# First attention: values projected in their own batch, opening block reordered, and one joint block in front of the second attention

### What does this kernel compute?

```python
# first attention, for each of the 16 batch elements
qh = split_heads(layernorm(x) @ wq + bq)      # 16 heads of 16
kh = split_heads(ctx @ wk + bk)               # 1601 keys
vh = split_heads(ctx @ wv + bv)
x = x + join(softmax(qh @ kh.T / 4) @ vh) @ wo + bo
# second attention, all 1024 tokens against 1024 keys
qh, kh, vh = split(layernorm(x) @ Wq), split(context @ Wk), split(context @ Wv)   # 8 heads of 128
sim = qh @ kh.T * 128 ** -0.5
mean = sim.mean(-1, keepdims=True)
x = x + join(softmax((sim - mean) * 1.5 + mean) @ vh) @ Wout + bout
```

### What does the change do?

In the opening block, the first context is loaded in four column pieces, the eight key units come first, one of them ahead of the transposes, then the shared unit, two value units and the transposes of the shared part; the query units have almost no projections between them, and half of the query loads are issued by ScalarE's queue. In the main block, value units 2 to 6 of a batch element are projected in that batch element's own pairs, and value units 0 and 1 in the one before it. The next context but one is loaded after the fourth key copy, and the shared part is stored after the eighth. The blocks of output projection and norm, and the six units of head 0, become one `joint_block`, which takes a list `early` of units that need no normalised rows.

```diff
-    odd_units = [("shared", 0)] + [("values", i) for i in range(V_UNITS)]
-    units = [unit for i in range(K_UNITS) for unit in (("keys", i), odd_units[i])] + [("turn", 0)]
+    first_units = [("keys", i) for i in range(K_UNITS)] + [("shared", 0), ("values", 0), ("values", 1), ("turn", 0)]
+    odd_slots = [(0, ("values", i)) for i in range(2, V_UNITS)] + [(1, ("shared", 0)), (1, ("values", 0)), (1, ("values", 1))]
+    slots = [slot for i in range(K_UNITS) for slot in ((1, ("keys", i)), odd_slots[i])] + [(1, ("turn", 0))]
...
+    def slots_of(b):
+        if b == 0:
+            return [slots[1], slots[0]] + slots[2:]
+        return slots if b < BATCH - 1 else [slot for slot in slots if slot[0] == 0]
...
-                    load_q(sp, 0, 0)
+                    load_q(sp, 0, 0, range(0, COPIES // 2))
                     sp.wait_ge(keys_split, CHUNKS_PER_GROUP)
...
+                    pe.wait_ge(keys_loaded, 32)
+                    pe.wait_ge(bank_ready, 1)
+                    project_first(0)
                     pe.wait_ge(ident_loaded, 16)
...
+                        if t == TILES // 2 - 1:
+                            project_first(1)
                     pe.wait_ge(query_loaded, 32)
                     for i, (m, half) in enumerate(q_units):
+                        if i == CHUNKS:
+                            project_first(2)
...
-                        project_first(EARLY + i)
-                    for u in range(EARLY + len(q_units), U):
+                    for u in range(3, FIRST_UNITS):
                         project_first(u)
...
+                    act.wait_ge(zeros_ready, 4)
+                    act.wait_ge(query_stored, 16 * 2 * len(q_units))
+                    load_q(act, 0, 0, range(COPIES // 2, COPIES))
...
                         stack_keys(sp, n)
-                        if n == GROUP_PAIRS - 1:
-                            store_shared(sp, b + 1)
+                        if n == GROUP_PAIRS - 1 and ctx_left:
+                            sp.wait_ge(projection_done, order_of(b, ("values", V_UNITS - 1)) + 1)
+                            load_ctx(sp, b + 2, parity)
+                    store_shared(sp, b + 1)
                     if q_left:
                         load_q(sp, b + 2, parity)
-                    if ctx_left:
-                        sp.wait_ge(projection_done, U * (b + 2))
-                        load_ctx(sp, b + 3, 1 - parity)
                     store_values(sp, b + 1, 1 - parity)
...
-                        if not last:
-                            project(pe, b + 1, 1 - parity, 2 * n, projected[:, 0], U * (b + 1) + 2 * n)
+                        fill(b, 2 * n, last)
...
-        add_projection(core, f"{layer}_out", heads_t, CHUNKS, wo, x)
...
-                norm_block(core, "wide_norm", x, xn, xn_t, True, moments_ready=True, loads=[(ctx[:], dram["L0_attn_ctx_t"])] + [
...
+                joint_block(core, "wide_joint", core.cross_heads_t, CHUNKS, core.cross_wo, xn, xn_t, loads=[(ctx[:], dram["L0_attn_ctx_t"])] + [
+                    (tile[h][:], dram[f"L0_attn_{n}"][h]) for h in range(2) for tile, n in ((w_k, "wk"), (w_v, "wv"), (w_q, "wq"))],
+                    task_loads=4, early=[keys_unit(0), keys_unit(1), values_unit(0), values_unit(1)],
+                    tasks=[queries_task(half) for half in range(HALVES)], turn_after=1)
...
-                for u in range(U):
-                    project(0, 0, u)
                 over_heads(head)
```

In `joint_block` TensorE runs:

```diff
+                if early:
+                    pe.wait_ge(tasks_loaded, 16 * task_loads)
+                    for j in range(CHUNKS):
+                        run_early(j)
                 turn(0)
-                pe.wait_ge(tasks_loaded, 16 * task_loads)
+                if early:
+                    run_early(CHUNKS)
+                else:
+                    pe.wait_ge(tasks_loaded, 16 * task_loads)
                 for i in range(turn_after):
                     run_task(i)
+                if early:
+                    run_early(CHUNKS + 1)
+                    pe.wait_ge(early_moved, len(early))
                 turn(1)
```

More of the change, by code:

```diff
@@ L329, in _, with run_early @@
                     last.then_inc(row_done, 1)
+                def run_early(j):
+                    if j >= CHUNKS:
+                        pe.wait_ge(early_moved, j - CHUNKS + 1)
+                    for lhs_t, rhs, place, start, stop in early[j][0]:
+                        last = nc.tensor.matmul(early_bank(j)[:, place], lhs_t, rhs, start=start, stop=stop)
+                    last.then_inc(early_ready, 1)
+                if early:
+                    pe.wait_ge(tasks_loaded, 16 * task_loads)
+                    for j in range(CHUNKS):
+                        run_early(j)
                 turn(0)
-                pe.wait_ge(tasks_loaded, 16 * task_loads)
+                if early:
+                    run_early(CHUNKS)
+                else:
+                    pe.wait_ge(tasks_loaded, 16 * task_loads)
                 for i in range(turn_after):
                     run_task(i)
+                if early:
+                    run_early(CHUNKS + 1)
+                    pe.wait_ge(early_moved, len(early))
                 turn(1)
@@ L411, in run_moves, with move_early @@
                             move(unit(i), None).then_inc(moved["act"], 1)
+                def move_early(j):
+                    act.wait_ge(early_ready, j + 1)
+                    early[j][1](early_bank(j)).then_inc(early_moved, 1)
                 for i in range(rounds):
                     root(i, 0)
+                if early:
+                    for j in range(CHUNKS):
+                        move_early(j)
                 move_turned(0)
+                if early:
+                    move_early(CHUNKS)
                 for i in range(rounds):
@@ L575, in cross_attention_block, with order_of @@
     V_UNITS = len(v_units)
-    odd_units = [("shared", 0)] + [("values", i) for i in range(V_UNITS)]
-    units = [unit for i in range(K_UNITS) for unit in (("keys", i), odd_units[i])] + [("turn", 0)]
-    U = len(units)
+    first_units = [("keys", i) for i in range(K_UNITS)] + [("shared", 0), ("values", 0), ("values", 1), ("turn", 0)]
+    odd_slots = [(0, ("values", i)) for i in range(2, V_UNITS)] + [(1, ("shared", 0)), (1, ("values", 0)), (1, ("values", 1))]
+    slots = [slot for i in range(K_UNITS) for slot in ((1, ("keys", i)), odd_slots[i])] + [(1, ("turn", 0))]
+    U, FIRST_UNITS = len(slots), len(first_units)
     assert U == 2 * PAIRS + 1
+    def slots_of(b):
+        if b == 0:
+            return [slots[1], slots[0]] + slots[2:]
+        return slots if b < BATCH - 1 else [slot for slot in slots if slot[0] == 0]
+    def order_of(b, unit):
+        if b == 0 and unit in first_units:
+            return first_units.index(unit)
+        if (0, unit) in slots:
+            return FIRST_UNITS + U * b + slots_of(b).index((0, unit))
+        return FIRST_UNITS + U * (b - 1) + slots_of(b - 1).index((1, unit))
     with ExitStack() as stack:
@@ L616, in load_ctx, with load_q @@
             sp.dma_start(ctx[parity][:], dram["ctx_t"][ds(b, 1)].rearrange("o p c n -> (o p) c n")).then_inc(ctx_loaded[parity], 16)
-        def load_q(sp, b, parity):
-            for copy in range(COPIES):
+        def load_q(sp, b, parity, copies=range(COPIES)):
+            for copy in copies:
                 for e in range(2):
@@ L644, in split_keys @@
             g, s, w = k_units[u]
-            pool.wait_ge(projection_moved, U * b + units.index(("keys", u)) + 1)
+            pool.wait_ge(projection_moved, order_of(b, ("keys", u)) + 1)
             if s == 0 and not (isinstance(b, int) and b == 0):
@@ L654, in split_shared @@
         def split_shared(pool, b):
-            pool.wait_ge(projection_moved, U * b + units.index(("shared", 0)) + 1)
+            pool.wait_ge(projection_moved, order_of(b, ("shared", 0)) + 1)
             if b > 0:
@@ L663, in split_parts @@
         def split_parts(pool, b):
-            for what, i in units:
+            for what, i in first_units if b == 0 else [unit for ahead, unit in slots if ahead == 1]:
                 if what == "keys":
@@ L668, in split_parts, with project @@
                     split_shared(pool, b)
-        def project(pe, b, parity, u, bank, moved):
-            if u == 0:
-                pe.wait_ge(ctx_loaded[parity], 8 * (b - parity) + 16)
+        def project(pe, b, unit, bank, moved):
+            parity = b % 2
+            what, n = unit
+            if what == "keys" and n == 0 and b > 0:
+                pe.wait_ge(ctx_loaded[parity], 8 * (b + parity))
             if moved > 0:
                 pe.wait_ge(projection_moved, moved)
-            what, n = units[u]
             if what == "keys":
@@ L700, in project, with move_projection @@
             last.then_inc(projection_done, 1)
-        def move_projection(dve, b, parity, u, bank):
-            dve.wait_ge(projection_done, U * b + u + 1)
-            what, n = units[u]
```

(102 more changed lines are left out.)

39 lines of the change are left out of this document (26 added, 13 removed).

### What does the profiler show before the change?

How to read it: one execution, slowest core, us unless ns; L and a number is a source line. 1 busy time by engine, 2 the same in 40 slices (tenths; PEclk the granted TensorE clock), 3 DMA queues, 4 the chain that set the end, 5 groups by cost and what they waited for, 6 DMA issues and landing times. The chain is left out here.

```text
span 2349.1 us, 39843 instructions
## 1 busy us (share of the span) xinstructions
PE 2168.8 (92%) x15922; PEld 1499.2 (64%) x15922; DVE 1315.5 (56%) x2292; ACT 997.3 (42%) x1868; POOL 331.6 (14%) x366
## 2 busy tenths in 40 slices
PE   7999999999999977999998899978999999887796
PEld 4777777777777754555554677854555554545795
DVE  4566666656665634555553344447777772667554
ACT  1555555555555552333433011114666665516121
POOL 3322222232222200000000000014000000000241
PEclk9999999999999978999999899998999999898798
DMA  6877776777777521000000212113111111013312
GB/s 200 197 171 183 179 174 154 173 178 171 183 178 176 127 59 51 6 12 6 6 1 1 115 68 94 55 45 78 28 33 36 24 24 31 23 43 136 135 48 78
DMA packets 101338, 216.18 MB, mean 92 GB/s; under 512 B 58738, under 2 KB 66299, under 8 KB 95428
## 3 DMA queue, kind: packets, MB, share of 16 engines
q1 hardware_dynamic: 98420, 204.93, 35.3%
q0 software_dynamic: 2208, 6.03, 0.8%
q10 hardware_dynamic: 528, 2.69, 0.4%
HBM read 91.16 MB, written 15.20 MB: 45 GB/s over the span
## 5 line engine op out<-in xcount | busy, mean ns | idle before, releaser
L1089 DVE TENSOR_REDUCE L_xattn_maxima<-L_xattn_scores 128x1 f32<-128x1024 f32 (+1 forms) x256 | 253.6, 991 | 239.4 <-PE L_xattn_scores L1012 239.0
L1156 ACT ACTIVATE L_xattn_probs_t<-L_xattn_turned 128x1024 f32<-128x1024 f32 (+1 forms) x256 | 220.8, 862 | 332.6 <-PE L_xattn_turned L1024 332.6
L1997 DVE TENSOR_REDUCE shared_half_maxima<-shared_ring 128x1 f32<-128x578 f32 (+1 forms) x251 | 244.4, 991 | 89.9 <-PE shared_ring L1903 87.1
L2077 ACT ACTIVATE shared_exps<-shared_scores 128x512 f32<-128x512 f32 (+1 forms) x416 | 225.7, 594 | 122.6 <-PE shared_scores L1924 122.0
L1168 ACT ACTIVATE L_xattn_probs<-L_xattn_scores,L_xattn_maxima 128x1024 f32<-128x1024 f32 (+1 forms) x256 | 235.6, 925 | 37.7 <-DVE L_xattn_maxima L1092 37.7
L1024 PEld LDWEIGHTS L_xattn_turned<-ident,L_xattn_probs 128*128 128x128 f32 x1664 | 197.3, 144 | 79.7 <-issue 46.7
L1024 PE MATMUL L_xattn_turned<-ident,L_xattn_probs 128*128 128x128 f32 x1664 | 233.9, 280 | 12.9 <-ACT L_xattn_probs_t L1156 12.0
L686 PE MATMUL L_xattn_projected<-L_xattn_wv,L_xattn_ctx 128*128 128x256 f32 x780 | 193.0, 389 | 0.0
L680 PE MATMUL L_xattn_projected<-L_xattn_ctx,L_xattn_wk 128*128 128x400 f32 x480 | 182.0, 501 | 0.0
L1012 PE MATMUL L_xattn_scores<-L_xattn_k_stack,L_xattn_q_stack 128*128 128x512 f32 (+1 forms) x512 | 159.0, 392 | 22.2 <-ACT L_xattn_probs L1168 11.0
L1924 PE MATMUL shared_scores<-shared_q,shared_k 128*128 128x512 f32 (+1 forms) x416 | 154.1, 449 | 0.1
(11 more groups left out here) (392 smaller groups left out, 3152.7 us busy)
## 6 DMA issues: line engine op xcount, KB each, us to landing
L_xattn_k_stack<-L_xattn_k_part SPq DMA_DIRECT2D x504, 200.2 KB, 4.3
L_xattn_ctx<-in_ctx_t SPq DMA_DIRECT2D x16, 1602.0 KB, 7.0
ffn_task<-in_ffn_task SPq DMA_DIRECT2D x16, 1024.0 KB, 6.7
experts_w_in<-in_expert_in SPq DMA_DIRECT2D x8, 1024.0 KB, 11.5
shared_k<-k_scratch SPq DMA_DIRECT2D x64, 100.1 KB, 3.3
L_xattn_q_stack<-q_scratch SPq DMA_DIRECT2D x128, 32.0 KB, 2.0
k_scratch<-L_xattn_shared_part SPq DMA_DIRECT2D x128, 32.0 KB, 1.7
shared_q<-q_scratch SPq DMA_DIRECT2D x64, 64.0 KB, 3.6
```

The lines of the kernel that those rows point to most:

```text
L1089: nc.vector.reduce_max(maxima[n % 2][:, half:half + 1], cols, axis=AX).then_inc(halves_maxed, 1)
L1156: nc.scalar.activation(probs_t[:, t:t + m, p * P:(p + 1) * P], turned_tiles[:, 0:m, :], ACT.Copy).then_inc(turned_moved, 1)
L1997: nc.vector.reduce_max(half_maxima[:, n, half:half + 1], found[:, 0:HALF_STARTS[half + 1] - HALF_STARTS[half]], axis=AX).then_inc(ring_max ...
L2077: nc.scalar.activation(exps[n % 2][0:m, h * BANK:(h + 1) * BANK], scores[0:m, h, :], ACT.Exp, scale=SCALE).then_inc(exps_done, 1)
```

### What were the times without the change?

| | |
|---|---|
| time, median of 3 runs | 2356.24 us (2355.89 to 2358.84) |
| profiled execution | 2351.33 us, span 2349.1 us |
| TensorE busy | 2168.8 us (92%) |
| VectorE busy | 1315.5 us (56%) |
| ScalarE busy | 997.3 us (42%) |
| GpSimd busy | 331.6 us (14%) |
| granted TensorE clock, mean | 0.959 |

### What did the forecast say?

The prediction took the transfer queue to bound the opening block, with TensorE waiting for ScalarE in the last batch; gains of 11 + 9 + 2 = 22 us off 2356.24 gave 2334 us, range 2322 to 2346.

### Did it help?

New time over old: 0.997, so close to no change.

The changed kernel takes 2349.16 us (median of 8 runs, 2344.94 to 2355.20) against 2356.18 us for the kernel before in the same comparison (median of 8, 2353.30 to 2359.41). The ratio is 0.997, with a 95% interval of 0.996 to 0.998: 7 us faster, where 22 us were forecast.

The account below looks back on a forecast made before the run.

Parts of the forecast that it names:

- In between nothing else is shorter: each batch keeps its 17 units: Main block between start and final batch: unit count per batch unchanged, so no time gained; context load later but no wait expected.
- Opening block: Start of the kernel, bound by the transfer queue: last query store near 27 us instead of 35, query loads halved; about 11 us gained.
- Joint block: Output projection to second attention's first scores: three blocks merged, two block ends go; 35.2 us becomes 26, a gain of 9.
- Last batch: End of the first attention: five value units moved here fill TensorE's waits and may hold the clock up; about 2 us gained.
- The strongest way to the other side: Context queued behind key copies lands some 2 us late in 14 batches, costing 28 us, about 2362 us; slower overall given 0.07.

### Why was the prediction wrong?

**The outcome and its main cause.** The kernel became faster, as forecast, but by 7.0 us (2356.18 to 2349.16 us) where 22 us were forecast. The gains came; two losses that were not forecast took most of them back. The larger one is the order of the value units. The first attention walks each batch element in eight pairs of heads, and TensorE projects two units of keys, values or the part shared with the later attention in every pair; one value unit is short, with 65 keys. With the short unit back in the last pair of each batch and nothing else altered, the changed kernel took 2333.10 us, 16.1 us less; the same move away from the last pair, made in the kernel before, cost it 16.1 us (2372.45 us).

**The step that failed: "In between nothing else is shorter: each batch keeps its 17 units".** The forecast put the change of the main block's time at nothing because the number of units stays the same. It does, but the time of a batch depends on which unit stands in which pair. A middle pair takes 5.62 us whether its value unit is full (1.97 us) or short (1.05 us); with the short one TensorE waits 0.75 us for ScalarE's exponentials. Only the last pair has a further unit, the transposes of the shared part, and with the short value unit they fit: 5.63 us. With a full one the pair takes 6.20 us, and the first pair of the next batch 6.01 instead of 5.62 us, as the one bank through which the units pass is emptied later. Together 1.0 us in each of about fifteen batches: 51.42 became 52.42 us. The forecast had read the wait of 0.32 us at the end of the last pair and used it only for the last batch.

**A second step was missing: what else runs where the second attention now starts.** GpSimd adds the output bias to `x` when the bias and the output weights have landed. Before, that fell into the projection of head 0, beside which VectorE only copies from the accumulator memory. Now the attention starts with its block, and the addition meets the first head: one VectorE instruction took 4.85 instead of 0.75 us, TensorE waited 3.12 us for it, and the stage took 370.3 instead of 363.9 us. With the addition left out the stage took 363.8 us. With the order of the units mended as well, leaving it out gave 4.3 us (2333.10 to 2328.83 us); by the traces of these two, 3.3 us lie where the addition stands.

**Opening block, forecast 11 us: 12.3 us in the traces.** The forecast was that the transfer queue ends this block and that fewer projections between the queries and a second queue for their loads shorten it. The mechanism was right: the last query store was issued by 25.7 us instead of 35.4, two queues shared the query loads, and the copies still ended last. The loads took 1.8 us instead of 5.95, less than the half that was forecast; the key copies behind them took 8.7 instead of 8.3 us, and the first scores started 3.0 instead of 1.8 us behind the last copy's issue.

**Joint block, forecast 9 us: 9.9 us** (36.8 to 26.9 us). The size was right, and keys and values of head 0 did run under the norm's work. One of its reasons was miscounted: two block ends were to go, and one went. Behind the first attention, engines started after a block end three times before (at 891.4, 900.9 and 909.1 us), and twice now (at 896.4 and 921.8 us). ScalarE's root for the second half waits in its order until the first value unit is moved (VectorE is idle for 2.6 us), which the forecast did not price separately.

**Last batch, forecast 2 us: 6.5 us** (66.4 to 59.9 us). The forecast was that five value units moved into the last batch fill waits there and hold the clock up. The mechanism was right and the size too small: TensorE ran 525 matmuls in the shorter stretch instead of 491, and its mean granted clock was 0.83 instead of 0.69. How much of the 6.5 us is the clock was not taken apart.

**The strongest way to the other side did not occur.** It was that the context of a coming batch lands too late, as its load now stands behind the key copies in the queue. The load landed in a median of 8.2 us, and TensorE never waited for it.

**What stays open.** The traces add up to 4 us slower and the medians to 7 us faster, since both profiled executions lie off their medians by 5 to 6 us, in opposite directions; in which stage these 11 us fall is not known. They go along with the granted clock: the profiled execution of the kernel before had a mean of 0.959, eight other runs of it 0.953 to 0.958, while that of the changed kernel had 0.959 and its seven other runs 0.960 to 0.964.

In the trace of the changed kernel some 7 us are waits of TensorE for issue, mostly in the weighing, against 0.3 us before; they were not isolated, and were 3.0 us with the short unit last. So some 4 of the 18.2 us by which these two traces differ in the fourteen batches are such waits, and the longer pairs are 14; that the waits hang on the order of the units is not shown.

With both losses taken out the kernel took 2328.83 us, 27.6 us less than before it (2356.39 us), a little more than the 22 us that were forecast. That run leaves out the bias addition; what the kernel would take with the addition at another place was not tried.

### What carries over to other kernels?

When units of work are dealt out over a loop, do not count them: write down for each slot what ends its turn, and put the short unit where a slot has something extra to hold. A slot that is held by another engine gives nothing back for a shorter unit. And when a stage is pulled forward, list everything that used to run beside the stage that vanished, as it will now run beside something else.

### What did the runs show of the hardware?

GpSimd's addition of 4.51 us held a VectorE instruction that reads and writes the on-chip memory for nearly its whole length (4.85 against 0.75 us; 4.82 us in the kernel with the short unit last), while a VectorE copy out of the accumulator memory beside the same addition kept its 0.69 us. The follow-up cost differed from run to run: in one execution the 3.12 us wait of TensorE was followed by scores at 3.62 us for four matmuls instead of 1.88, in another a wait of 3.08 us at the same place was followed by 1.88 us.

Most waits for issue stood at nearly the same places in two executions of programs that agree up to there: 1.34 us at 290.2 us and 1.51 us at 448.4 us in the changed kernel, 1.32 us at 287.9 us and 1.50 us at 446.0 us in the kernel without the bias addition, 2.3 to 2.4 us earlier in both cases, as the whole stretch is. Not all of them did: the kernel without the addition had a further one of 0.70 us at 843.9 us. That points to the program more than to the execution; what they are was not tried.
